# Exclusive backward recurrence, values in place and a new slot table in the first attention of a four-stage kernel

## The chip, the cores and the metric

The kernel runs on one core of a Trainium2 chip. The metric is the device time of one execution in microseconds (us), from start to end of the program; lower is better. The engines are PE (matmul), DVE (vector), ACT (scalar activation), POOL (GpSimd, which here also issues the software DMAs) and SP (which issues the loads).

## The reference

Four residual stages on x of shape (4, 256, 256), with a side input k of the same shape that is also v in the recurrences:

```
x = x + attn0(wkv(x, k, k, w0, u0))     # queries, keys and values are one projection, RMS-normed three ways (gains g1, g2, g3)
x = x + ffn0(wkv(x, k, k, w1, u1))      # fp8 quantised linear
x = x + attn1(wkv(x, k, k, w2, u2))     # rotary, block mask, softmax
x = x + ffn1(wkv(x, k, k, w3, u3))      # ternary weights, int8 rows

wkv: ek = exp(min(k, 30)); ekv = ek * v; euk = exp(min(u + k, 30))
     df, nf = forward scans  s = s * decay + (ek | ekv)
     db, nb = backward scans s = s * decay + (ek | ekv)
     sigmoid(x) * (nf + nb - ekv + euk * v) / (df + db - ek + euk) * f(time)
attn0: att = q k^T / 4;  score = softmax(att, rows) + softmax(att, columns);  (score v) W
```

A backward scan holds its own token, as the forward one does, so one of them is subtracted again.

## The kernel before, in words

Tensors lie channel-major: 128 partitions, and per batch b (of 4) a segment of 512 columns, two halves of 256 tokens. There are 16 recurrence steps n = 4l + b, one for each stage l and batch b. A step is: ACT `prepare(n)` writes exp(k + u) into `mid` and the decays into `DT`; DVE `inputs(n)` makes `mid` = (min(exp(k+u)) - ek, that times v), and for l = 0 also `vf`, `ek` and `ekv` of the batch; DVE runs two forward scans (`ahead`, L656) into `fwd` and two backward ones (`behind`, L662) into `bwd`; then the sum fwd + mid + bwd is formed. Steps 0 and 1 (`EARLY = 2`) form it by four DVE additions each (`summed`, L670 and L672); later ones by two accumulating DMAs issued on POOL (`fwd<-mid`, L307, then `fwd<-bwd`, L310). ACT `wkv(n)` takes the reciprocal of the denominator by Ln and Exp, and DVE `gate(n)` (L631) multiplies. The tiles form a ring of three.

The first attention (l = 0) runs in slots p = 0 to 40, written out by hand: each engine has one in-order queue, and a loop over p says what it issues in slot p. Slot p < 32 handles head pair p % 8 of batch p // 8: PE `scores0(p)`, ACT exponentials (an even slot: one instruction of 1024 columns, L490; an odd slot: four of 256 with row sums, L498), DVE `sums` (L759) in odd slots, and in even ones `v_over_sums` (L767, L771) and `group_out` (L782, L787); PE `values0` and `turn_rows` in odd ones. Between them lie the preparations of the next batch: DVE `gated(0, b)` (L689), PE `project0` (L1041), ACT Square (L444), DVE sum of squares (L694), ACT rs = 1/sqrt (L449, L451), DVE `normed` (L702) into `kp`, POOL `v_rows` (L317: `vt` = kp * g3), PE `turn` (transposes, L1053), ACT `kT_copy` (L458, L459), DVE `low_parts` (L712, L714); and those of the batch before: PE `turn_y` (L1097), ACT `yT_copy` (L465), PE `project_out` (L1105), DVE `residual` (L719). With j = p % 8, the next batch is gated at j = 0, projected at 1, squared and normed at 2, turned at 4, copied at 5, and its low parts are made at 6. `PM`, one pair of PSUM banks, carries projection, turned rows and outputs in turn. Recurrence steps 2 to 9 have `inputs` at p = 0, 4, ..., 28, `ahead` one slot later, `behind` two, ACT `wkv` six and `gate` seven.

What follows (the fp8 layer, the second attention in slots of its own with recurrence steps 10 to 15, the last feed-forward) is issued as before by the change.

Of the kernel before, what the change touches and what calls it, by code (L numbers as in the profile page):

```python
# [47 lines left out]
    "cond_sum", "cond_tanh", "decay_exp", "ek_raw", "ekv_done", "decay_ready", "decay_edge", "prep_done",  # L48
# [7 lines left out]
    "proj0_done", "sq0_done", "ss0_done", "rs0_done", "k0_done", "v0_done", "ktr0_done", "kT0_done", "qT0_done",  # L56
# [15 lines left out]
def build(nc, xT_d, kT_d, vec_d, cond_d, gains_d, gcol_d, attn0_d, ffn0_d, bias0_d, attn1_d, w1_d, w2_d,  # L72
          ident_d, rope_d, out_d):
    ctx = ExitStack()
    with ctx:
# [33 lines left out]
        gains = sb("gains", [P, 3, D])  # L109
# [5 lines left out]
        gcol = sb("gcol", [P, 3])  # L115
# [13 lines left out]
        rsum = sb("rsum", [P, 2, 4, TT])  # L129
        rrec = sb("rrec", [P, 4, 4, TT])  # L130
# [34 lines left out]
        w1f = ek[:, :]  # L165
        w2f = ekv[:, :]
# [22 lines left out]

        def wkv_at(n):  # L190
            return n // B, n % B, n % RING


        EARLY = 2
        WKV0 = {4 * i: EARLY + i for i in range(PAIRS)}
# [21 lines left out]
        SLOTS0 = B * PAIRS + 9  # L217

# [75 lines left out]
        def _(pool):  # L294
# [42 lines left out]
            pool.wait_ge(S["gains_done"], 1)  # L337
            v_rows(0)
            for p in range(B * PAIRS):
                if p % PAIRS == 4 and p // PAIRS + 1 < B:  # L340
                    v_rows(p // PAIRS + 1)
                for n in steps0(p, 0):
                    wkv(n)
# [3 lines left out]
            pool.wait_ge(S["v0_done"], B)  # L347
# [3 lines left out]
            nc.gpsimd.memset(vt[:, :, :, D:2 * D], 1.0).then_inc(S["v_ones"], 1)  # L351
# [20 lines left out]
        def _(act):  # L372
# [63 lines left out]
            prepare(2)  # L436

            def rms(b):
# [5 lines left out]
                nc.scalar.activation(sq, PM[:, 0, :], ACT.Square).then_inc(S["sq0_done"], 1)  # L444
                act.wait_ge(S["ss0_done"], b + 1)
# [15 lines left out]
            def yT_copy(b, turned, used, done):  # L461
                act.wait_ge(S[turned], b + 1)
                if b >= 1:
                    act.wait_ge(S[used], b)
                nc.scalar.activation(yT[:], PM[:, 1, :].rearrange("p (h t) -> p h t", h=HALF),  # L465
                                     ACT.Copy).then_inc(S[done], 1)
# [7 lines left out]

            rms(0)
            wkv(1)
            act.wait_ge(S["gains_done"], 1)
            kT_copy(0)
            for p in range(SLOTS0):
                b, j = divmod(p, PAIRS)  # L480
                for n in steps0(p, 6):
                    wkv(n)
                for n in steps0(p, -1):
                    prepare(n)
                if p < B * PAIRS:
# [6 lines left out]
                    else:  # L492
# [3 lines left out]
                        for i in range(2):  # L496
                            for v in range(TT):
                                nc.scalar.activation(E[:, p % 4, i, v * T:(v + 1) * T], PS[:, 2 + i, v * T:(v + 1) * T],  # L498
                                                     ACT.Exp, bias=negc[:], scale=escale[:],
                                                     accum_out=rsum[:, q % 2, 2 + i, v:v + 1]).then_inc(S["e0_done"], 1)  # L500
                if p % 2 == 0 and 0 <= p // 2 - 2 < B * CH:
                    rows_copy(p // 2 - 2, "pv0_done", "turned0_done", "rows0_done")
                if j == 2 and b + 1 < B:
                    rms(b + 1)
                if j == 5 and b + 1 < B:
                    kT_copy(b + 1)
                if j == 7 and 1 <= b <= B:
                    yT_copy(b - 1, "ytr0_done", "out0_done", "yT0_done")
# [44 lines left out]
            for p in SLOTS1:  # L553
# [62 lines left out]
        def _(dve):  # L616
# [17 lines left out]
            def inputs(n):  # L634

                l, b, r = wkv_at(n)
                if l == 0:
                    dve.wait_ge(S["ek_raw"], b + 1)
                    dve.wait_ge(S["decay_ready"], 1)
                    link(nc.vector.tensor_scalar(vf[:, seg(b)], kT[:, seg(b)], fb[:, b:b + 1], None, ALU.mult))  # L640
                    link(nc.vector.tensor_scalar(ek[:, seg(b)], ek[:, seg(b)], EXP30, None, ALU.min))
                    nc.vector.tensor_tensor(ekv[:, seg(b)], ek[:, seg(b)], vf[:, seg(b)],
                                            ALU.mult).then_inc(S["ekv_done"], 1)
# [4 lines left out]
                nc.vector.tensor_tensor(mid[:, r, 1], mid[:, r, 0], vf[:, seg(b)], ALU.mult).then_inc(S["mv_done"], 1)  # L648
                if n >= RING:
# [3 lines left out]
            def ahead(n, i):  # L653
                l, b, r = wkv_at(n)
                src = (ek, ekv)[i]
                nc.vector.tensor_tensor_scan(fwd[:, r, i], DT[n % 2][:, 0:SEG], src[:, seg(b)], 0.0, ALU.mult,  # L656
                                             ALU.add).then_inc(S["scan_done"], 1)
# [16 lines left out]
            def wkv(steps, p):  # L674

                for n in steps(p, 0):
                    inputs(n)
# [14 lines left out]
            def normed(b):  # L692
                dve.wait_ge(S["sq0_done"], b + 1)
                nc.vector.tensor_reduce(ss[:], sq.rearrange("p (h d) -> p h d", d=D), AX, ALU.add).then_inc(S["ss0_done"], 1)  # L694
                dve.wait_ge(S["rs0_done"], 2 * b + 2)
                dve.wait_ge(S["pads_set"], 3)
                if b >= 2:
                    dve.wait_ge(S["ktr0_done"], b - 1)
                    dve.wait_ge(S["v0_done"], b - 1)

# [42 lines left out]
            nc.vector.tensor_scalar(gains[:, 2], gains[:, 2], 1 / UP, None, ALU.mult).then_inc(S["gains_done"], 1)  # L743
            inputs(1)
            ahead(1, 0)
            behind(1, 0)
            normed(0)
            summed(1, 0, "den_early")
            ahead(1, 1)
            behind(1, 1)  # L750
            low_parts(0)
            summed(1, 1, "num_early")
            gate(1)

            def sums(p):
# [3 lines left out]
                ins = nc.vector.tensor_reduce(rsum[:, q % 2, 0:2, :],  # L759
# [3 lines left out]
            def v_over_sums(q):  # L763
# [4 lines left out]
                if c == 0:  # L768
                    dve.wait_ge(S["v0_done"], b + 1)
                rows = vt[:, b % 2].rearrange("p (v h) e -> p v h e", v=TT)[:, :, 4 * c:4 * c + 4, :]  # L770
                nc.vector.tensor_tensor(rows[:, :, :, D:2 * D], rows[:, :, :, 0:D],  # L771
                                        rrec[:, q % 4].rearrange("p g v -> p v g")[:, :, :, None]
                                        .broadcast_to([P, TT, 4, D]), ALU.mult).then_inc(S["vcols_done"], 1)

            def group_out(q):
# [29 lines left out]
            for p in range(SLOTS0):  # L805
                b, j = divmod(p, PAIRS)
                if j == 6 and b + 1 < B:
                    low_parts(b + 1)
# [10 lines left out]
                if j == 0 and b + 1 < B:  # L819
                    gated(0, b + 1)  # L820
                if j == 2 and b + 1 < B:
# [591 lines left out]
```

## Time and profile before

| | us |
|---|---|
| runs of the kernel before | 412.5, 415.94 (median 414.22) |
| the profiled execution, its own time | 414.54 |
| its span, first to last instruction | 412.7 |
| DVE busy | 296.2 (72%) |
| PE busy | 271.3 (66%) |
| ACT busy | 208.1 (50%) |
| POOL busy | 39.1 (9%) |

The span is 1.84 us below the execution's own time; what is between them lies before the first and after the last instruction. Busy shares are means over the whole span. The first attention ends at about 166 us with the residual of its last batch. A row of a timeline gives start, length, engine, line, operation and, in brackets, the idle time before it and who ended it; lengths overlap by about 0.1 us where an instruction is followed directly by another, so that the step from start to start is what counts in a full queue.

### The profile page before, as it was taken

How to read it: one execution, taken by the hardware profiler on the slowest of the kernel's cores; microseconds unless marked ns; L12 is line 12 of the kernel's file. 1: busy time of each engine (PE TensorE's matmuls, PEld its weight loads, DVE VectorE, ACT ScalarE, POOL GpSimd, SP SyncE). 2: the span in 40 equal slices, each digit the busy share in tenths (PEclk: the TensorE clock that was granted, in tenths of full speed). 3: DMA queues.
4: the chain of work that ended last, by engine and by line, in shares of the span. 5: the costliest groups of instructions: out<-in, count | busy, mean ns of one | idle time of the engine just before them, and what ended most of it. 6: DMA issues, size and time to landing. Idle time of an engine off the chain costs nothing.

```text
span 412.7 us, 5220 instructions
## 1 busy us (share of the span) xinstructions
PE 271.3 (66%) x1867; PEld 154.4 (37%) x1867; DVE 296.2 (72%) x536; ACT 208.1 (50%) x422; POOL 39.1 (9%) x61
## 2 busy tenths in 40 slices
PE   0143747537539567637866777979897997976745
PEld 0122313214314224315422345536464553633633
DVE  3998999899798986774498788774657337055761
ACT  5615695866875954352342327614466344231631
POOL 3110120210210113000010101110000000000000
PEclk9999855958957958995775689778799698595996
DMA  7100235346244352005023523483000000000001
GB/s 229 64 0 1 53 57 96 59 77 173 52 76 78 60 100 46 1 1 103 0 51 57 109 39 68 87 239 67 0 2 2 0 2 0 2 0 2 25 25 52
DMA packets 8089, 22.22 MB, mean 54 GB/s; under 512 B 1536, under 2 KB 2944, under 8 KB 7680
## 3 DMA queue, kind: packets, MB, share of 16 engines
q0 software_dynamic: 4032, 14.68, 18.9%
q1 hardware_dynamic: 4032, 7.21, 5.2%
q8 instruction: 15, 0.25, 0.2%
q14 instruction: 10, 0.08, 0.1%
HBM read 6.16 MB, written 1.05 MB: 17 GB/s over the span
## 4 chain that ended last, share of the span: by engine, by line
DVE 37%; PE 35%; issue 12%; ACT 10%; DMA 4%; POOL 0%; DVEq 0%; ACTq 0%; POOLq 0%
DVE fwd L656 5%; PE PS L1222 5%; PE PM L1105 4%; PE PS L1112 4%; PE PM L1053 3%; PE PO L1238 3%; PE PM L1166 3%; DVE kp L885 3%; DVE bwd L662 2%; PE PM L1175 2%; DMA fwd<-mid 2%; DMA fwd<-bwd 2%; ACT E L498 2%; DVE rsum L759 2%; PE PS L1284 2%
## 5 line engine op out<-in xcount | busy, mean ns | idle before, releaser
L885 DVE TENSOR_REDUCE kp<-PS 128x2 f32<-128x256 f32 x64 | 32.3, 550 | 18.1 <-PE PS L1199 18.0
L576 ACT ACTIVATE E<-PS 128x384 f32<-128x384 f32 x64 | 27.8, 488 | 32.3 <-PE PS L1222 32.3
L1112 PE MATMUL PS<-identb 128*128 128x512 bf16 x86 | 32.5, 468 | 16.5 <-ACT E L576 8.7
L498 ACT ACTIVATE E<-PS,negc,escale 128x256 f32<-128x256 f32 x64 | 35.2, 569 | 6.9 <-PE PS L1067 6.9
L1053 PE MATMUL PM<-ident,kp 128*128 128x128 f32 x128 | 24.4, 353 | 13.9 <-DVE kp L702 8.6
L1080 PE MATMUL PO<-E,vt 128*32 128x256 f32 x256 | 24.5, 518 | 12.0 <-DVE ytok L787 9.2
L1088 PE MATMUL PO<-ident,yc 128*128 128x128 f32 x64 | 16.9, 354 | 20.4 <-ACT yc L473 20.3
L490 ACT ACTIVATE E<-PS,negc,escale 128x1024 f32<-128x1024 f32 x16 | 19.2, 1201 | 20.5 <-PE PS L1067 20.5
L1067 PE MATMUL PS<-TP 32*128 32x256 f16 x256 | 20.2, 335 | 9.9 <-DVE TP L714 6.1
L1053 PEld LDWEIGHTS PM<-ident,kp 128*128 128x128 f32 x128 | 19.4, 182 | 19.0 <-issue 9.0
L1041 PE MATMUL PM<-w,sg 128*128 128x256 f32 x32 | 12.2, 545 | 21.0 <-DVE sg L689 21.0
L414 ACT ACTIVATE fwd<-fwd,lnmin 128x512 f32<-128x512 f32 x16 | 11.7, 734 | 26.1 <-DMA fwd<-bwd 22.5
L307 POOL DMA_DIRECT2D fwd<-mid x14 | 12.2, 873 | 133.6 <-DVE fwd L656 133.6
L1166 PE MATMUL PM<-G,sg 128*128 128x512 f32 x32 | 19.7, 773 | 3.9 <-ACT TP L602 2.1
L719 DVE TENSOR_TENSOR xT<-PM,xT 128x512 f32<-128x512 f32 x8 | 5.5, 692 | 20.3 <-PE PM L1105 20.3
L759 DVE TENSOR_REDUCE rsum<-E 128x4 f32<-128x1024 f32 x16 | 19.3, 1206 | 0.4 <-ACT E L490 0.4
L656 DVE TENSOR_TENSOR_SCAN fwd<-DT,ek 128x512 f32<-128x512 f32 x16 | 19.5, 1216 | 0.0
L662 DVE TENSOR_TENSOR_SCAN bwd<-DT,ek 128x512 f32<-128x512 f32 x16 | 19.4, 1213 | 0.0
L656 DVE TENSOR_TENSOR_SCAN fwd<-DT,ekv 128x512 f32<-128x512 f32 x16 | 19.2, 1201 | 0.0
L662 DVE TENSOR_TENSOR_SCAN bwd<-DT,ekv 128x512 f32<-128x512 f32 x16 | 19.2, 1199 | 0.0
L310 POOL DMA_DIRECT2D fwd<-bwd x14 | 12.1, 861 | 73.0 <-DVE bwd L662 44.4
L1088 PEld LDWEIGHTS PO<-ident,yc 128*128 128x128 f32 x64 | 7.6, 164 | 28.6 <-ACT yc L473 25.7
(179 smaller groups left out, 614.9 us busy)
## 6 DMA issues: line engine op xcount, KB each, us to landing
fwd<-mid POOLq DMA_DIRECT2D x14, 512.0 KB, 4.6
fwd<-bwd POOLq DMA_DIRECT2D x14, 512.0 KB, 4.5
kT<-in_kT SPq DMA_DIRECT2D x4, 256.0 KB, 4.4
xT<-in_xT SPq DMA_DIRECT2D x4, 256.0 KB, 5.8
G<-in_attn SPq DMA_DIRECT2D x1, 1024.0 KB, 5.0
ek<-in_w SPq DMA_DIRECT2D x1, 1024.0 KB, 5.2
ekv<-in_w SPq DMA_DIRECT2D x1, 1024.0 KB, 9.2
out<-mid SPq DMA_DIRECT2D x8, 128.0 KB, 1.7
```

The lines of the kernel that those rows point to most:

```text
L498: nc.scalar.activation(E[:, p % 4, i, v * T:(v + 1) * T], PS[:, 2 + i, v * T:(v + 1) * T], ACT.Exp, bias=negc[:], scale=escale[:], accum_o ...
L576: nc.scalar.activation(E[:, p % 4, i, 0:384], PS[:, i, 0:384], ACT.Exp, scale=QSCALE).then_inc(S["e1_done"], 1)
L656: nc.vector.tensor_tensor_scan(fwd[:, r, i], DT[n % 2][:, 0:SEG], src[:, seg(b)], 0.0, ALU.mult, ALU.add).then_inc(S["scan_done"], 1)
L662: nc.vector.tensor_tensor_scan(bwd[:, r, i][:, ::-1], DT[n % 2][:, 1:SEG + 1][:, ::-1], src[:, seg(b)][:, ::-1], 0.0, ALU.mult, ALU.add).t ...
L759: ins = nc.vector.tensor_reduce(rsum[:, q % 2, 0:2, :], E[:, p % 4].rearrange("p i (v t) -> p i v t", v=TT), AX, ALU.add)
L885: nc.vector.tensor_reduce(kp[:, b % 2, u * H + 2 * j:u * H + 2 * j + 2, D], PS[:, at0:at0 + 2, lo:hi], AX, ALU.max, negate=True).then_inc( ...
L1053: ins = nc.tensor.transpose(PM[:, c // 2, at:at + P], src.rearrange("p g s -> p (g s)"), ident[:])
L1080: ins = nc.tensor.matmul(PO[SLOT * g:SLOT * (g + 1), q % 2, 0:T], vt[:, b % 2, v * H + 4 * c + g, :], E[:, (2 * q + g // 2) % 4, g % 2, v ...
L1088: ins = nc.tensor.transpose(PO[:, q % 2, T + u * P:T + (u + 1) * P], yc[:, q % 2, u * P:(u + 1) * P], ident[:])
L1112: nc.tensor.matmul(bank, identb[:], identb[:, None, :].broadcast_to([P, 4, P]), start=True, stop=True)
L1166: ins = nc.tensor.matmul(PM[:, u, :], sg[:, seg(b, k * T + u * P, P)], w1a[:, k, 0:2, :].rearrange("p n c -> p (n c)"), start=(k == 0), st ...
L1222: ins = nc.tensor.matmul(PS[:, i, 2 * v * P:2 * P + v * P], k[r:r + ROWS, c, v * P:(v + 1) * P], q[r:r + ROWS, c, v * P:2 * P], start=True ...
```

## The change

1. `behind` scans (state + src) * decay over inputs shifted by one column, so that the backward sum leaves out its own token. `ek` and `ekv` get a zero column between batches for that (two memsets on POOL). The subtraction of `ek` from `mid` goes: `scalar_tensor_tensor` becomes `tensor_scalar` (min) in all 16 steps.
2. `vf` of batches 1 to 3 is made by ACT instead of DVE.
3. `v_rows` on POOL goes; `v_over_sums` and `values0` read and write the rows of `kp` in place. g3 is applied as the scale of `yT_copy`. The ones in `vt` are set early on POOL. `normed(b)` waits for the values of batch b - 2 instead, and `v_over_sums` for the turn of its batch.
4. `EARLY` becomes 1: step 1 is summed by two POOL DMAs, its `wkv` on ACT and its `gate` on DVE move to slot 2, and `inputs(2)` moves ahead of `low_parts(0)`.
5. The preparations of each batch get slots of their own; sum of squares and `normed` are split.
6. `rsum` and `rrec` are laid out with the tile index outside.

```
-        EARLY = 2
-        WKV0 = {4 * i: EARLY + i for i in range(PAIRS)}
+        EARLY = 1
+        WKV0 = {4 * i: 2 + i for i in range(PAIRS)}
+        GATED0 = (None, 2, 7, 15)
+        PROJ0 = (None, 2, 8, 16)
+        RMS0 = (None, 3, 9, 17)
+        NORMED0 = (None, 4, 10, 18)
+        TURN0 = (None, 5, 11, 19)
+        COPY0 = (None, 6, 12, 20)
+        LOW0 = (None, 6, 13, 21)
+        TURN_Y0 = (14, 22, 30, 37)
+        PROJ_OUT0 = (15, 23, 31, 38)
+        RESIDUAL0 = (16, 24, 32, 40)
...
             # POOL
+            for tile in (ek, ekv):
+                nc.gpsimd.memset(tile[:, 0:N + B + 1:SEG + 1], 0.0).then_inc(S["ek_edge"], 1)
...
-            v_rows(0)
+            nc.gpsimd.memset(vt[:, :, :, D:2 * D], 1.0).then_inc(S["v_ones"], 1)
+            for n in range(EARLY, min(WKV0.values())):
+                wkv(n)
...
             # ACT
             wkv(0)
             prepare(2)
+            for b in range(1, B):
+                nc.scalar.activation(vf[:, seg(b)], kT[:, seg(b)], ACT.Copy, scale=fb[:, b:b + 1]).then_inc(S["vf_done"], 1)
...
             rms(0)
-            wkv(1)
...
+                if p == 2:
+                    wkv(1)
...
             # DVE, inputs(n)
-                nc.vector.scalar_tensor_tensor(mid[:, r, 0], mid[:, r, 0], EXP30, ek[:, seg(b)], ALU.min,
-                                               ALU.subtract).then_inc(S["m_done"], 1)
+                nc.vector.tensor_scalar(mid[:, r, 0], mid[:, r, 0], EXP30, None, ALU.min).then_inc(S["m_done"], 1)
...
             # DVE, behind(n, i)
-                nc.vector.tensor_tensor_scan(bwd[:, r, i][:, ::-1], DT[n % 2][:, 1:SEG + 1][:, ::-1],
-                                             src[:, seg(b)][:, ::-1], 0.0, ALU.mult,
-                                             ALU.add).then_inc(S["scan_done"], 1)
+                nc.vector.tensor_tensor_scan(bwd[:, r, i][:, ::-1], src[:, padded(b, 1)][:, ::-1],
+                                             DT[n % 2][:, 1:SEG + 1][:, ::-1], 0.0, ALU.add,
+                                             ALU.mult).then_inc(S["scan_done"], 1)
...
             # DVE, before the slots
             inputs(1)
-            ahead(1, 0)
+            for i in range(2):
+                ahead(1, i)
+            squares(0)
             behind(1, 0)
             normed(0)
-            summed(1, 0, "den_early")
-            ahead(1, 1)
             behind(1, 1)
+            inputs(2)
             low_parts(0)
-            summed(1, 1, "num_early")
-            gate(1)
...
             # DVE, slot p, in this order: low_parts, sums, v_over_sums, group_out, then
+                if p == 2:
+                    gate(1)
                 for n in steps0(p, 7):
                     gate(n)
+                for bb in due(GATED0, p):
+                    gated(0, bb)
+                for bb in due(RESIDUAL0, p):
+                    residual("out0_done", bb + 1, 0, bb)
                 wkv(steps0, p)
+                for bb in due(RMS0, p):
+                    squares(bb)
+                for bb in due(NORMED0, p):
+                    normed(bb)
```

## Rows read from the trace of the kernel before

**Rows 1.** Windows: length, busy PE, PEld, DVE, ACT, POOL, granted clock, DMA share, GB/s.

```profile
42.00:68.50 26.50, 14.55 (x133) 6.80 (x135) 25.47 (x39) 19.59 (x47) 4.92 (x5) 0.61 0.37 70
68.50:98.70 30.20, 18.31 (x150) 9.77 (x154) 27.38 (x41) 21.04 (x52) 4.77 (x5) 0.72 0.37 70
...
181.00:412.70 231.70, 176.51 (x1168) 103.32 (x1168) 143.21 (x292) 92.40 (x159) 10.64 (x14) 0.78 0.19 42
```

**Rows 2.** Waits of DVE from 0 to 160 us: total, times, longest.

```profile
DVE xT L719 <- PE PM L1105: 3.9, 2, 2.6
DVE ss L694 <- ACT kp L444: 2.9, 2, 1.7
DVE kp L702 <- ACT rs L451: 2.6, 4, 0.7
DVE ytok L787 <- PE PM L1097: 1.4, 2, 0.7
```

**Rows 3.** DVE groups by form, 0 to 160 us: busy, mean ns, idle before.

```profile
L759 DVE TENSOR_REDUCE rsum<-E 128x4 f32<-128x1024 f32 x16 | 19.3, 1206 | 0.4 <-ACT E L490 0.4
...
L662 DVE TENSOR_TENSOR_SCAN bwd<-DT,ek 128x512 f32<-128x512 f32 x10 | 12.1, 1212 | 0.0
...
L631 DVE SCALAR_TENSOR_TENSOR G<-fwd 128x512 f32<-128x512 f32 x10 | 10.0, 996 | 0.5 <-ACT fwd L416 0.3
...
L645 DVE SCALAR_TENSOR_TENSOR mid<-mid,ek 128x512 f32<-128x512 f32 x10 | 6.8, 684 | 0.1
...
L670 DVE TENSOR_TENSOR fwd<-fwd,bwd 128x512 f32<-128x512 f32 x4 | 2.7, 687 | 0.1
...
L672 DVE TENSOR_TENSOR fwd<-fwd,mid 128x512 f32<-128x512 f32 x4 | 3.7, 931 | 0.1
...
L640 DVE TENSOR_SCALAR vf<-kT,fb 128x512 f32<-128x512 f32 x4 | 1.9, 482 | 0.7 <-POOL fb L327 0.7
L641 DVE TENSOR_SCALAR ek<-ek 128x512 f32<-128x512 f32 x4 | 1.8, 438 | 0.1
```

**Rows 4.** Timelines of POOL and DVE, one collision: start, length, instruction.

```profile
81.44 1.60 POOL L317 TENSOR_TENSOR vt<-kp,gains 128x512 f32<-128x512 f32 x1
...
81.36 2.24 DVE L631 SCALAR_TENSOR_TENSOR G<-fwd 128x512 f32<-128x512 f32 x1
```

**Rows 5.** Timeline of DVE: the low parts of batch 2, in slot 14.

```profile
89.18 1.25 DVE L712 SCALAR_TENSOR_TENSOR TP<-TP,gcol,PM 128x1024 f16<-128x1024 f16 x1
```

**Rows 6.** Timeline of PE: two projections, scores, two turns.

```profile
39.18 3.78 PE L1041 MATMUL PM<-w,sg 128*128 128x256 f32 x8 [1.86 <-DVE sg L689]
...
48.43 1.97 PE L1053 MATMUL PM<-ident,kp 128*128 128x128 f32 x8 [0.92 <-DVE kp L702]
...
78.14 1.09 PE L1053 MATMUL PM<-ident,kp 128*128 128x128 f32 x8 [1.17 <-DVE kp L702]
...
102.21 1.99 PE L1041 MATMUL PM<-w,sg 128*128 128x256 f32 x8
104.14 0.64 PE L1067 MATMUL PS<-TP 32*128 32x256 f16 x16
```

**Rows 7.** Timeline of ACT, slots 10 and 13.

```profile
74.83 0.60 ACT L444 ACTIVATE kp<-PM 128x512 f32<-128x512 f32 x1
...
83.67 1.05 ACT L458 ACTIVATE TP<-PM 128x1024 f16<-128x1024 f32 x1
84.58 1.15 ACT L459 ACTIVATE TP<-PM,gq 128x1024 f16<-128x1024 f32 x1
```

**Rows 8.** The page's groups: the two forms of exponential on ACT.

```profile
L498 ACT ACTIVATE E<-PS,negc,escale 128x256 f32<-128x256 f32 x64 | 35.2, 569 | 6.9 <-PE PS L1067 6.9
...
L490 ACT ACTIVATE E<-PS,negc,escale 128x1024 f32<-128x1024 f32 x16 | 19.2, 1201 | 20.5 <-PE PS L1067 20.5
```

**Rows 9.** The chain that ended last, end of the first attention.

```profile
148.43 4.52 DMA fwd<-mid
153.23 4.50 DMA fwd<-bwd
```

More of the change, by code:

```diff
@@ L128, in build @@
         vt = sb("vt", [P, 3, TT * H, 2 * D])
-        rsum = sb("rsum", [P, 2, 4, TT])
-        rrec = sb("rrec", [P, 4, 4, TT])
+        rsum = sb("rsum", [P, 2, TT, 4])
+        rrec = sb("rrec", [P, 4, TT, 4])
         ytmp = sb("ytmp", [P, TT, 4, D])
@@ L459, in kT_copy, with yT_copy @@
                 nc.scalar.activation(qhigh[b % 2], rows, ACT.Copy, scale=gq[:]).then_inc(S["kT0_done"], 1)
-            def yT_copy(b, turned, used, done):
+            def yT_copy(b, turned, used, done, scale=1.0):
                 act.wait_ge(S[turned], b + 1)
@@ L465, in yT_copy @@
                 nc.scalar.activation(yT[:], PM[:, 1, :].rearrange("p (h t) -> p h t", h=HALF),
-                                     ACT.Copy).then_inc(S[done], 1)
+                                     ACT.Copy, scale=scale).then_inc(S[done], 1)
             def rows_copy(q, ready, used, done):
@@ L676, in wkv @@
                 for n in steps(p, 0):
-                    inputs(n)
+                    if n != 2:
+                        inputs(n)
                 for n in steps(p, 1):
@@ L806, in _ @@
                 b, j = divmod(p, PAIRS)
-                if j == 6 and b + 1 < B:
-                    low_parts(b + 1)
+                for bb in due(LOW0, p):
+                    low_parts(bb)
                 if p == (B - 1) * PAIRS + 1:
@@ L818, in _ @@
                     group_out(p // 2 - 3)
-                if j == 0 and b + 1 < B:
-                    gated(0, b + 1)
-                if j == 2 and b + 1 < B:
-                    normed(b + 1)
-                if j == 0 and b >= 2:
-                    residual("out0_done", b - 1, 0, b - 2)
+                if p == 2:
+                    gate(1)
                 for n in steps0(p, 7):
                     gate(n)
+                for bb in due(GATED0, p):
+                    gated(0, bb)
+                for bb in due(RESIDUAL0, p):
+                    residual("out0_done", bb + 1, 0, bb)
                 wkv(steps0, p)
+                for bb in due(RMS0, p):
+                    squares(bb)
+                for bb in due(NORMED0, p):
+                    normed(bb)
                 if p == 2:
@@ L1124, in _ @@
                     values0((p - 3) // 2)
-                if j == 1 and b + 1 < B:
-                    project0(b + 1)
-                if j == 4 and b + 1 < B:
-                    turn(b + 1, 0, "ktr0_done", [("k0_done", b + 2)] + ([("x_done", b - 1)] if b >= 2 else []))
-                if j == 6 and 1 <= b <= B:
-                    turn_y(b - 1, "ytr0_done", [("y0_done", CH * b), ("qT0_done", 2 * min(b + 2, B))])
-                if j == 7 and 1 <= b <= B:
-                    project_out(w0[:, 1], "yT0_done", b, "out0_done")
+                for bb in due(PROJ0, p):
+                    project0(bb)
+                for bb in due(TURN0, p):
+                    turn(bb, 0, "ktr0_done", [("k0_done", bb + 1)] + ([("x_done", bb - 2)] if bb >= 3 else []))
+                for bb in due(TURN_Y0, p):
+                    turn_y(bb, "ytr0_done", [("y0_done", CH * (bb + 1)), ("qT0_done", 2 * min(bb + 3, B))])
+                for bb in due(PROJ_OUT0, p):
+                    project_out(w0[:, 1], "yT0_done", bb + 1, "out0_done")
                 if p == (B - 1) * PAIRS:
```

102 lines of the change are left out of this document (49 added, 53 removed).

## The prediction

> **What bounds the kernel now.** I read the windows by stage first. Between 42 and 68.5 us DVE is busy for 25.5 of 26.5 us, in the next 30.2 us for 27.4, while PE and ACT have a quarter and more of their time free; from 181 us on DVE has 143 of 232 us, and PE leads [rows 1]. So up to about 158 us the time is DVE's queue plus its waits, and nearly every microsecond taken from that queue counts; after it only what stands in the chain counts. The waits of DVE up to 160 us come next: few, and most of them belong to the steps that the change moves: 2.9 us for ACT's Square, 2.6 for its rs, 1.4 for the turned outputs, 3.9 for the projected outputs [rows 2]. Third, the groups by form: the gate has a mean of 996 ns where other instructions on two inputs of that size have 684 to 687, and the last addition of the early steps 931 [rows 3]. The timeline shows why: the gate at 81.36 us takes 2.24 us while POOL forms `vt` beside it, in 1.60 us [rows 4]. The chain ends this stage with the two accumulating DMAs of step 9, which start when DVE has done its forward scans [rows 9]. So the gain of the stage is what DVE has gained when it gets there, at slot 29; work on DVE behind that point is not part of the sum.
>
> **What leaves DVE's queue before slot 29.** All of it by rows 2 and 3.
> - Step 1's additions: two of L670 and two of L672, 4 x 0.69 = 2.75 us, and one of them met POOL: the four of L672 average 0.93, so 4 x 0.24 = 0.97 more. Together 3.7.
> - `vf` of three batches: 3 x 0.48 = 1.4. ACT pays some 0.6 each, in its wait for the first projection; nothing is queued there that is late.
> - `mid` without its subtraction: the new form is that of L641, 0.44 against 0.68. Steps 0 to 8, 9 x 0.24 = 2.2.
> - Collisions with POOL: ten gates above the undisturbed 0.69, 10 x 0.31 = 3.1. No computing of POOL is left in the slots, so this goes whole.
> - Waits: rs 2.6 (the sum of squares is now two scans or one slot ahead of `normed`), Square 2.9, turned outputs 1.4 (`turn_y` stood behind `low_parts` of slot 14, which is now in slot 13), and of the projected outputs the first, 3.9 - 2.6 = 1.3, for the same reason. Together 8.2. About 1.1 more is the first `low_parts` waiting for ACT, which stood behind `wkv(1)`; that ACT work leaves its place too.
>
> Sum 19.7 us, if nothing came in their place.
>
> **What comes in their place.** Here I replayed the queues slot by slot with the old lengths, and found five new waits of DVE.
> 1. Before the slots. DVE has lost 3.7 us of filler, so it reaches `low_parts(0)` about 0.8 us before ACT has copied, and then has nothing until the first exponential is through: scores about 1.0 and L490 1.2 [rows 8], with hand-overs 2.4 us. Sum 3.2, nearly certain.
> 2. Batch 1, Square. It is gated in slot 2, behind the gate of step 1, some 41.4 us. The projection is slow there now: 3.78 us [rows 6]. PE then owes the scores of slot 3 (1.0), ACT four exponentials of 0.57 less overlap (2.2, rows 8) and Square (0.6, rows 7): squares at 49.1. DVE has two scans of 1.13 from start to start, 0.9 of its cast and weight maximum and one `sums` in between, and stands from 45.7 on: 3.4 us.
> 3. Batches 1 to 3, `low_parts`. Before, batch 2 was turned from 78.14 and its low parts began at 89.18, with no wait [rows 5, 6]: 11 us. Now two of those slots are gone. PE turns in 1.1 to 1.95 us, then must do the scores of slot 12 (0.6 to 1.0), ACT their exponential (1.1), a row copy (0.3) and the two copies (0.9 + 1.1, rows 7): 5.2 to 6.5 us. DVE has in that time one `sums` 1.1, one gate 0.6, the small ones of slot 12 (1.0) and two inputs 1.1, that is 3.8. Wait 1.4 to 2.7 for batch 2 and for batch 3; for batch 1, with 3.4 us of work, 1.7 to 3.0.
> 4. Batch 2, Square: from the gating on, projection 2.0 to 3.8, scores 0.64 to 1.0, exponentials 2.2, Square 0.6: 5.5 to 7.6 against 5.4 of DVE's own (small ones 1.0, inputs 1.1, `sums` 1.1, two scans 2.3). With the queueing of slot 8 I take 0.8 to 2.2.
> 5. Batch 3, Square: the same with a residual of 0.6 more on DVE, and the projection behind `project_out`, so fast: 0 to 1.0.
>
> Low ends 3.2 + 3.4 + 4.5 + 0.8 + 0 = 11.9; high ends 3.2 + 3.4 + 8.4 + 2.2 + 1.0 = 18.2. The ends differ by PE's level. The projection at 39.18 took 3.78 us and that at 102.21 took 1.99; turns took 1.97 and 1.09 [rows 6], a ratio of nearly 2, and the granted clock of these windows is 0.61 and 0.72 [rows 1], a mix of the levels of 1.2 and 2.4 GHz. PE idles ahead of the projection of batch 2 and of every turn, which speaks for the slow price; it has just worked ahead of batch 3's. I take the middle, 15.0 us. Gain at slot 29: 19.7 - 15.0 = 4.7, and step 9's `mid` 0.24: 4.9.
>
> By the Trainium skill (TensorE: Matmul & The Clock Gate, The HAM clock gate) PE runs at 1.2 GHz after idling and reaches 2.4 GHz only in sustained work. That rule speaks against a table that puts a wait ahead of each projection and turn: by it the high ends hold and the gain is 19.7 - 18.2 + 0.2 = 1.7 us; it is the second case below. The trace bears it out in part: the turn at 78.14 was fast although PE had idled for 1.17 us in front of it.
>
> **The edits with no term.** The two edge memsets and the ones of `vt` fall into POOL's idle time before its first DMA. Step 1's DMAs take 4.5 us each [rows 9] and a hand-over, about 34.7 us at the end, where ACT wants the sum at 38.4; behind them on POOL waits only step 2, whose scans end later. `gate(1)` on DVE waits for ACT `wkv(1)` at 40.0 and DVE is there at 40.2; were it 2 us later, all of slot 2 would stand. `normed(b)`'s wait for the values of batch b - 2 is met about 4 us ahead; `v_over_sums`'s for the turn long ahead. The layout of `rsum` is 0 (same elements). The scale of `yT_copy` costs up to 0.1 as for L459 against L458 [rows 7]. No trace of before shows a scan that adds first; the nearest rows are the scans, 1.21 us [rows 3], with two dependent operations per element either way: I take 0 and price the other under the rivals.
>
> **After the first attention** six more `mid` lose 0.24 each. Only those in the chain count, the first at the start of the second attention among them; where PE leads nothing does. Bounds 0 and 1.4; I take 0.8. POOL's shorter tail is hidden.
>
> Sum: 4.9 + 0.8 = 5.7. From the profiled execution's 414.54 that gives 408.8; that execution stands 0.3 above the median of 414.22, so 408.5, 1.4% faster. One measurement of this kernel tells about 2% from no change.
>
> **The rivals.**
> - *Forecast*, middle prices: 406 to 411. Chance 0.50.
> - *PE slow in every batch*: gain 19.7 - 18.2 + 0.2 + 0.8 = 2.5, so 411.7. For it: waits ahead of each; against: the fast turns at 78.14. Chance 0.20.
> - *The new waits are mostly absent*, because ACT or PE reach the copies ahead of what I replayed and only items 1 and 2 stay: 19.7 - 6.6 + 0.2 + 0.8 = 14.1, so 400.1. For it: PE and ACT have a quarter of their time free [rows 1]; against: items 3 and 4 are chains through three queues, not a matter of load. Chance 0.22, with what lies between it and the forecast (400 to 406).
> - *Slower: the backward scan with the addition first.* Place: L662, 20 instructions before 158 us, all in DVE's queue. If its loop took one more cycle per element, a half of what the present 1.21 us for 512 elements has, it would be 0.5 us each, 10 us, and 12 more after, some 3 of those 6 us in the chain: 408.5 + 13 = 421.5, and above 422.5 if more of the later ones stand in the chain. It decides from 0.3 us per scan on (20 x 0.3 = 6, the whole gain). Against: both operations are already chained through the element before. Chance 0.05.
> - *The change does not do what it says*: without POOL's work the gates still stall, since the DMAs' issues on POOL cause it. Then 3.1 + 1.0 are not gained: 412.6. Against: the gates without `vt` beside them are at 0.69 and the issues do lie in their time. Chance 0.03.
>
> **How the numbers follow.** The likeliest is the forecast, 408.5. The range takes in the slow case (411.7) with a microsecond of spread, and reaches 402 of the fast one: 402 to 412.5. Faster by over 2% means below 405.9: all of the third case, and a little of the forecast: 0.26. Slower by over 2% means above 422.5: a part of the scan's case: 0.04. Within 2%: 0.70.
>
> **What would show it.** POOL without a tensor operation in the slots; all gates at 0.69; L662's successor at 1.2; the new `mid` at 0.44. DVE idle about 2.4 us before the first `sums`, 3 before the second sum of squares, and 1.5 to 3 before each later `low_parts`, released by ACT's copy; no idle time before `normed`. The first DMA of step 9 at 143.4 instead of 148.4 us. The prediction is wrong if `low_parts` shows no wait (then near 400 to 404), or if the waits of Square and copies are each above 3 us (then 412 and more), or if the part behind 160 us changes by over 2 us.

## The result, and the profile after

The changed kernel took 419.55 us (median of 11 runs, 417.14 to 421.17), the kernel before 415.63 beside it (median of 10 runs); the ratio is 1.013, 95% interval 1.0093 to 1.0166. The ratio compares means and leaves out the two runs of the kernel before, 419.43 and 419.93 us, that fell in a slower state of the chip (the mean of its other eight is 414.3), so it can't be formed from the two medians. The change is slower by 1.3%, where 1.4% faster was forecast; the time lies outside the stated range. The profiled execution of after took 416.17 us, less than any of the eleven, with a span of 414.4: behind the first attention it happened to be short, as the end of the experiments shows. There is one trace of this kernel.

The forward scans of step 9 are the landmark of the prediction. On DVE's timeline, before and after:

```profile
145.56 1.22 DVE L656 TENSOR_TENSOR_SCAN fwd<-DT,ek 128x512 f32<-128x512 f32 x1
...
150.82 1.21 DVE L671 TENSOR_TENSOR_SCAN fwd<-DT,ek 128x512 f32<-128x512 f32 x1
```

They begin 5.26 us later instead of 4.9 earlier. 5.26 us is 1.3% of the whole: the loss lies ahead of this point. The timeline of DVE in the first 25 us, before:

```profile
8.66 0.69 DVE L645 SCALAR_TENSOR_TENSOR mid<-mid,ek 128x512 f32<-128x512 f32 x1
...
18.38 0.69 DVE L689 SCALAR_TENSOR_TENSOR sg<-sg,G 128x512 f32<-128x512 f32 x1
```

DVE and POOL in the same stretch, after:

```profile
8.62 4.54 DVE L659 TENSOR_SCALAR mid<-mid 128x512 f32<-128x512 f32 x1
13.19 0.69 DVE L661 TENSOR_TENSOR mid<-mid,vf 128x512 f32<-128x512 f32 x1
...
22.19 0.69 DVE L705 SCALAR_TENSOR_TENSOR sg<-sg,G 128x512 f32<-128x512 f32 x1
```

```profile
7.87 1.80 POOL L342 MEMSET kp<- 128x2048 f32 x1
9.61 1.80 POOL L343 MEMSET kp<- 128x2048 f32 x1
11.35 0.20 POOL L344 MEMSET ones<- 128x128 f32 x1
11.50 1.37 POOL L345 MEMSET vt<- 128x1536 f32 x1
```

The first `mid`, an instruction that everywhere else takes 0.42 us, takes 4.54. It ends 0.29 us after the last of POOL's memsets. The first segment is gated at 22.19 us, 3.8 later than before. The waits of DVE from 0 to 160 us of after stand against [rows 2]:

```profile
DVE TP L729 <- ACT TP L468: 9.2, 4, 3.1
...
DVE ss L710 <- ACT kp L451: 5.5, 3, 3.5
DVE rsum L775 <- ACT E L501: 2.4, 1, 2.4
DVE kp L719 <- ACT rs L460: 2.0, 1, 2.0
DVE rrec L783 <- ACT E L509: 1.5, 2, 1.0
...
DVE sg L705 <- DVE G L642: 0.5, 1, 0.5
DVE xT L736 <- PE PM L1124: 0.3, 1, 0.3
```

In the windows by stage (the columns of [rows 1]), DVE is busy for 76% from 42 to 73 us, where the kernel before had it full (25.47 of 26.5 us). In the second window below it has 25.61 of 32.3 us, against 27.52 in the same stretch of the kernel before:

```profile
42.00:73.00 31.00, 16.35 (x116) 8.48 (x116) 23.57 (x34) 20.81 (x50) 3.42 (x4) 0.72 0.28 56
...
102.30:134.60 32.30, 20.04 (x165) 10.99 (x164) 25.61 (x42) 23.16 (x56) 3.18 (x4) 0.77 0.45 98
```

In the list of waits, the copies (TP) and Square (ss) have become the great waits, as item 3 and items 2, 4 and 5 of the prediction said; the waits for turned outputs are gone, that for rs is a single one of 2.0 us where there were four of 0.65. The groups by form against [rows 3]:

```profile
L677 DVE TENSOR_TENSOR_SCAN bwd<-ek,DT 128x512 f32<-128x512 f32 x10 | 12.1, 1213 | 0.0
...
L659 DVE TENSOR_SCALAR mid<-mid 128x512 f32<-128x512 f32 x10 | 8.3, 830 | 0.1
...
L642 DVE SCALAR_TENSOR_TENSOR G<-fwd 128x512 f32<-128x512 f32 x9 | 6.1, 683 | 0.1
```

The scan that adds first has its old 1.21 us, and the nine gates have a mean of 0.68: none of the long gates is left. The mean of `mid`, 830 ns, is nine of 0.42 and one of 4.54. The last new thing is around 102 us, on the page's chain, SP's timeline and ACT's:

```profile
97.40 4.36 DMA fwd<-mid
102.04 10.04 DMA fwd<-bwd
112.11 0.73 ACT fwd L419
```

```profile
102.39 0.33 SPq L295 DMA_DIRECT2D G<-in_attn  x1
```

```profile
112.11 0.72 ACT L419 ACTIVATE fwd<-fwd,lnmin 128x512 f32<-128x512 f32 x1 [2.67 <-DMA fwd<-bwd]
...
115.09 0.23 ACT L460 ACTIVATE rs<-rs 128x32 f32<-128x32 f32 x1
```

The backward accumulation of step 5 is issued at 102.04 and lands after 10.04 us, where that of the kernel before took 4.7; at 102.39, right behind the gating of batch 3, SP starts the 1 MB load of the second attention's weights. ACT stands for 2.67 us, and everything behind it in its queue, rs of batch 3 too, is late.

### The profile page after: what moved, and what is told of

It reads as the page before. It is cut to its first block, busy times and chain, and to the rows that moved or that the text cites. A ratio compares the mean times of both kernels' runs of the same rounds, so it can differ in the third digit from the quotient of the medians.

```text
span 414.4 us, 5212 instructions
## 1 busy us (share of the span) xinstructions
PE 274.5 (66%) x1867; PEld 156.2 (38%) x1867; DVE 288.1 (70%) x529; ACT 210.1 (51%) x425; POOL 35.3 (9%) x61
## 4 chain that ended last, share of the span: by engine, by line
PE 35%; DVE 32%; issue 11%; ACT 11%; DMA 10%; POOL 0%; DVEq 0%; ACTq 0%; POOLq 0%
DMA fwd<-bwd 6%; DMA fwd<-mid 5%; PE PS L1241 4%; DVE fwd L671 4%; PE PM L1072 4%; PE PM L1185 3%; PE PS L1131 3%; DVE kp L904 3%; PE PM L1124 3%; PE PO L1257 3%; DVE bwd L677 2%; PE PM L1194 2%; PE PS L1303 2%; PE PM L1060 2%; DVE mid L659 2%
## 5 line engine op out<-in xcount | busy, mean ns | idle before, releaser
L904 DVE TENSOR_REDUCE kp<-PS 128x2 f32<-128x256 f32 x64 | 32.3, 550 | 17.3 <-PE PS L1218 17.2
L509 ACT ACTIVATE E<-PS,negc,escale 128x256 f32<-128x256 f32 x64 | 35.2, 568 | 10.5 <-PE PS L1086 10.5
L1099 PE MATMUL PO<-E,kp 128*32 128x256 f32 x256 | 25.5, 535 | 7.8 <-DVE ytok L802 7.8
L1086 PE MATMUL PS<-TP 32*128 32x256 f16 x256 | 22.1, 333 | 7.7 <-DVE TP L731 4.8
L419 ACT ACTIVATE fwd<-fwd,lnmin 128x512 f32<-128x512 f32 x16 | 11.7, 729 | 26.5 <-DMA fwd<-bwd 23.7
L1060 PEld LDWEIGHTS PM<-w,sg 128*128 128x128 f32 x32 | 9.0, 296 | 32.3 <-DVE sg L705 30.4
L677 DVE TENSOR_TENSOR_SCAN bwd<-ek,DT 128x512 f32<-128x512 f32 x16 | 19.4, 1214 | 0.0
L677 DVE TENSOR_TENSOR_SCAN bwd<-ekv,DT 128x512 f32<-128x512 f32 x16 | 19.2, 1200 | 0.0
```

Of the source, the lines that this page charges most:

```text
L677: nc.vector.tensor_tensor_scan(bwd[:, r, i][:, ::-1], src[:, padded(b, 1)][:, ::-1], DT[n % 2][:, 1:SEG + 1][:, ::-1], 0.0, ALU.add, ALU.m ...
L904: nc.vector.tensor_reduce(kp[:, b % 2, u * H + 2 * j:u * H + 2 * j + 2, D], PS[:, at0:at0 + 2, lo:hi], AX, ALU.max, negate=True).then_inc( ...
L1060: ins = nc.tensor.matmul(PM[:, 0, u * C:(u + 1) * C], sg[:, seg(b, k * T + u * P, P)], w0[:, 0, k, :], start=(k == 0), stop=(k == HALF - 1))
L1086: ins = nc.tensor.matmul(PS[:, 2 * (p % 2) + i, u * T:(u + 1) * T], khl[b % 2][r:r + SLOT, c, u * P:(u + 1) * P], q[b % 2][r:r + SLOT, c, ...
L1099: ins = nc.tensor.matmul(PO[SLOT * g:SLOT * (g + 1), q % 2, 0:T], kp[:, b % 2, v * H + 4 * c + g, :], E[:, (2 * q + g // 2) % 4, g % 2, v ...
```

## The experiments

Each trace is read at the same landmark. "Scans 9" is the start of step 9's forward scans on DVE's timeline, in one execution; the ratio is against runs of the kernel before taken beside each kernel.

| kernel | scans 9, us | median us | ratio, 95% interval |
|---|---|---|---|
| before | 145.56 | 415.63 | 1 |
| the change | 150.82 | 419.55 | 1.013 (1.0093 to 1.0166) |
| e1 memsets later | 145.08 | 414.52 | 1.0004 (0.9969 to 1.0038) |
| e2 part 1 alone | 146.20 (second trace) | 412.68 | 0.993 (0.9897 to 0.9963) |
| e3 load later | 148.78 | 415.77 | 1.0026 (0.9992 to 1.0059) |
| e4 low parts later | 145.28 | 413.13 | 0.9949 (0.9906 to 0.9992) |
| e5 all three | 141.71 | 408.11 | 0.9835 (0.9784 to 0.9886) |
| e6 values in place alone | 141.43 | 408.27 | 0.9856 (0.9792 to 0.9921) |
| e7 parts 1, 2, 3, 6, old slots | 137.93 | 402.03 | 0.9687 (0.9656 to 0.9718) |
| e8 first `mid` with two inputs | 147.58 | 414.68 | 0.9991 (0.9962 to 1.0021) |
| e9 chain spread | 138.20 | 404.9 | 0.9746 (0.9698 to 0.9794) |
| e10 e7 with step 1 by DMA | 138.87 | 407.86 | 0.981 (0.9749 to 0.9871) |

The landmark has a spread of its own. The two traces of e2, one program, place it at 149.25 and 146.20 us, and e1 and e8, which remove one and the same cause, at 145.08 and 147.58. A shift of 2 or 3 us in one trace is therefore read only together with the waits that came or went. e5, e6, e7, e9 and e10 have four runs each.

**e1, POOL's memsets later.** In the changed kernel:

```diff
+            pool.wait_ge(S["mv_done"], 1)
             nc.gpsimd.memset(kp[:, 0], 0.0)
```

> The changed kernel, with POOL's memsets of kp, ones and vt held until DVE has made step 0's mid (they began at 7.87 us). Theory (the first mid, now a one-input instruction, is blocked while POOL writes its memsets): the first mid takes 0.45 us instead of 4.54, the first gated segment comes about 3.8 to 4.1 us earlier (near 18.2 instead of 22.19), and the whole follows: ratio to the kernel before about 1.003 instead of 1.013. Rival (the first mid waits for something else that the profile books to it, such as ACT's writing of mid or of DT, or is slow because its code is new): it stays at 4.5 us and the ratio at 1.013.

```profile
8.68 0.43 DVE L660 TENSOR_SCALAR mid<-mid 128x512 f32<-128x512 f32 x1
...
18.14 0.69 DVE L706 SCALAR_TENSOR_TENSOR sg<-sg,G 128x512 f32<-128x512 f32 x1
```

0.43 us, and the segment is gated at 18.14, 4.05 us earlier. The rival falls: nothing but POOL's work was moved. Scans 9 come 5.7 us earlier, more than the 4.1 of the cause (the other waits are some 1.3 us shorter in this trace), and the whole loses its 1.3%.

**e8, the same instruction in another form.** POOL's memsets stay beside it:

```diff
-  nc.vector.tensor_scalar(mid[:, r, 0], mid[:, r, 0], EXP30, None, ALU.min)
+  # n == 0 alone
+  nc.vector.scalar_tensor_tensor(mid[:, r, 0], mid[:, r, 0], EXP30, mid[:, r, 0], ALU.min, ALU.min)
```

> The changed kernel with step 0's mid alone written as a two-input instruction (min with 30's exponential, then min with itself: the same values), POOL's memsets where the change has them. Theory (the one-input form, which runs at twice the rate, is held while POOL writes; the two-input form is not): this mid takes 0.69 us with the memsets beside it, the first segment is gated at about 18.4 instead of 22.19 us, ratio about 1.001 as with the memsets moved. Rival (any instruction at this place is held, by data or by a queue): it stays at 4.5 us, 1.013.

```profile
8.95 0.69 DVE L660 SCALAR_TENSOR_TENSOR mid<-mid 128x512 f32<-128x512 f32 x1
...
18.68 0.69 DVE L710 SCALAR_TENSOR_TENSOR sg<-sg,G 128x512 f32<-128x512 f32 x1
```

```profile
8.20 1.80 POOL L342 MEMSET kp<- 128x2048 f32 x1
9.95 1.80 POOL L343 MEMSET kp<- 128x2048 f32 x1
...
11.84 1.38 POOL L345 MEMSET vt<- 128x1536 f32 x1
```

0.69 us, with memsets running ahead of it, beside it and behind it. So it is the form of the instruction together with POOL's memsets that costs 4.1 us, neither alone. Scans 9 come 3.2 us earlier here and the ratio is 0.9991, as expected; the other waits are some 0.7 us longer than in after.

**e2 and e2b, part 1 alone in the kernel before** (padded `ek` and `ekv` with their edge memsets), of which the core is:

```diff
-  scalar_tensor_tensor(mid[:, r, 0], mid[:, r, 0], EXP30, ek[:, seg(b)], ALU.min, ALU.subtract)
+  tensor_scalar(mid[:, r, 0], mid[:, r, 0], EXP30, None, ALU.min)
-  tensor_tensor_scan(bwd..., DT..., src[:, seg(b)][:, ::-1], 0.0, ALU.mult, ALU.add)
+  tensor_tensor_scan(bwd..., src[:, padded(b, 1)][:, ::-1], DT..., 0.0, ALU.add, ALU.mult)
```

> The kernel before with part 1 of the change alone: zero columns in ek and ekv, the backward scan that adds first, mid without its subtraction. Theory of the blocked mid: step 0's mid takes about 4.5 us, the nine mid of steps 1 to 9 take 0.43 instead of 0.68, so the start of step 9's forward scans is 4.1 - 8 x 0.24 = about 2 us later than at 145.56, and the ratio about 1.005; the scans stay at 1.20 to 1.22 us. Rival (the new scan form or the shifted columns cost time, or the first mid is slow only together with the other parts): scans above 1.3 us, or first mid at 0.5 us and the whole faster by 2 us.

> The kernel before with part 1 alone, once more for its trace. Theory: the first mid ends when POOL's last memset has ended, about 11.9 us (3.2 us long, since the memset of vt, 1.4 us, is not there yet), and step 9's forward scans start within 1.5 us of 145.56. Rival: they start near 149, as in the first trace of this kernel.

The first trace is of an execution of 418.14 us, 5.5 above its kernel's median; `mid` takes 3.22 us in it and scans 9 stand at 149.25. The second (one execution, 410.6 us) gives:

```profile
8.67 3.22 DVE L650 TENSOR_SCALAR mid<-mid 128x512 f32<-128x512 f32 x1
11.92 0.69 DVE L652 TENSOR_TENSOR mid<-mid,vf 128x512 f32<-128x512 f32 x1
```

```profile
7.92 1.80 POOL L339 MEMSET kp<- 128x2048 f32 x1
9.66 1.80 POOL L340 MEMSET kp<- 128x2048 f32 x1
11.41 0.20 POOL L341 MEMSET ones<- 128x128 f32 x1
```

The memset of `vt` is not there, and `mid` takes 1.3 us less, not the 4.5 us that e2 expected: its end follows POOL's last memset by 0.29 us in after and by 0.28 here. Scans 9 stand at 146.20, within 1.5 us of the kernel before as e2b expected; the first trace, 3.7 later, does not. The whole did not follow: 0.993 was measured where 1.005 was expected. In the second trace the part behind step 10's `mid` takes 227.1 us against 232.0 before, but by the last paragraph of this section that part varies without the change; why the mean of the runs is lower is open.

**e3, the load later.** In the changed kernel:

```diff
             sp.wait_ge(S["a_done"], B)
+            sp.wait_ge(S["qT0_done"], 2 * B)
             sp.dma_start(w1a, attn1_d)
```

> The changed kernel, with SP's 1 MB load of the second attention's weights held until the low parts of batch 3 are made (about 126 us) instead of following the last gated segment of the first attention (102.4 us). Theory (the load, now a slot earlier, shares the DMA engines with step 5's backward accumulation, which lands after 10.0 us instead of 4.4, and ACT stands behind it): that DMA lands in about 4.5 us, ACT's wait of 2.67 us at 112 and DVE's of 1.99 us for rs at 115.4 go, step 9's forward scans start about 2 to 2.5 us earlier, ratio about 1.007. Rival (rs is late because of PE's scores or of ACT's own load): DVE's wait of 1.99 us stays and nothing moves, 1.013.

```profile
DVE TP L730 <- ACT TP L469: 9.8, 4, 3.1
...
DVE rrec L784 <- ACT E L510: 0.3, 1, 0.3
```

Step 5's backward accumulation, issued at 102.85 us, lands after 4.4 us. The wait for rs is gone, that for the exponentials fell from 1.5 to 0.3 (and this one stands behind scans 9), scans 9 come 2.04 us earlier, ratio 1.0026 where 1.007 was expected. The theory holds in its place, by the landing and the two waits; its size, 2.04 us, is within what two traces differ by, and the ratio fell further.

The other traces bear out what makes the collision. The load was issued 0.35 us behind this accumulation in e1 and e8 too, and it landed after 10.0 and 10.1 us, with waits for rs of 3.1 and 3.3 us. In the kernel before the load came 2.75 us behind it (98.81 against 96.06), in e4 1.8 (99.10 against 97.31), and it landed after 4.7 in both. So it is the load's start right behind the accumulation's that costs, and the change brought the two together. How the load holds it up, by shared DMA engines as e3 supposes or in another way, no run separates.

**e4, low parts later.**

```diff
-        LOW0 = (None, 6, 13, 21)
+        LOW0 = (None, 7, 14, 22)
```

> The changed kernel with low_parts of batches 1, 2 and 3 in slots 7, 14 and 22 instead of 6, 13 and 21; nothing else. Theory (DVE waits at low_parts because it reaches it 2 to 3 us before ACT has copied, work of its own being queued behind): the waits of 3.10, 2.12 and 2.88 us go, waits of some 0.7 us twice for the turned outputs come back, step 9's forward scans start 5 to 6 us earlier, ratio about 1.000. Rival (the chain through PE and ACT has the same length and the wait only moves to the next thing that DVE needs of them): the same total of DVE waits, no shift, 1.013.

```profile
DVE ss L710 <- ACT kp L451: 6.2, 3, 3.5
DVE xT L736 <- PE PM L1124: 6.0, 3, 2.9
...
DVE ytok L802 <- PE PM L1116: 1.4, 2, 0.7
DVE TP L729 <- ACT TP L468: 1.1, 1, 1.1
```

The waits of 8.1 us for the copies of batches 1 to 3 are gone, and the one ahead of the slots (1.1) stays; scans 9 moved by 5.54. The rival, no shift, falls, but it had half a point: up to scans 9, waits for turned outputs (1.4), projected outputs (3.1 instead of 0.3), even exponentials (1.7 more) and batch 2's Square (2.26 instead of 1.53) came back, 6.6 us in all. What makes the balance is that the waits of e3's cause, 2.0 for rs and 1.5 for the exponentials, went as well: in e4 the load starts 1.8 us behind step 5's accumulation, not 0.35, and does not hold it up (see e3). The ratio of 0.9949, below the expected 1.000, fits that.

**e5, the three repairs together** (the diffs of e1, e3 and e4).

> The changed kernel with all three repairs: POOL's memsets behind step 0's mid, the 1 MB load behind the low parts of batch 3, low_parts in slots 7, 14 and 22. If the three causes (blocked mid, shared DMA engines, waits for the copies) are separate, their shifts of step 9's forward scans (5.7, 2.0 and 5.5 us) nearly add: start near 139 instead of 150.82 us, ratio about 0.983 to 0.988. Rival (they overlap, since each only gives DVE time to reach the next wait): start near 143 to 145, ratio about 0.995.

141.71: the shifts of 5.7, 2.0 and 5.5 sum to 13.3, of which 9.1 came. They overlap: e4 had already removed e3's collision, so its 2.0 us are counted twice. The ratio is in the expected place.

**e6, values in place alone, in the kernel before.** `v_rows` and its waits go, `v_over_sums` and `values0` use `kp`, `yT_copy` takes g3 as its scale:

```diff
-            v_rows(0)
-                rows = vt[:, b % 2].rearrange(...)
+                rows = kp[:, b % 2, 0:TT * H].rearrange(...)
-  matmul(PO[...], vt[:, b % 2, v * H + 4 * c + g, :], E[...])
+  matmul(PO[...], kp[:, b % 2, v * H + 4 * c + g, :], E[...])
```

> The kernel before with part 3 alone: no v_rows on POOL, values read and written in kp, g3 as scale of yT_copy. Theory (POOL's tensor_tensor of 1.6 us holds up DVE's two-input instructions): the gates at 81 and 113 take 0.69 instead of 2.24 us, the addition at 28.7 0.69 instead of 1.65, step 9's forward scans start 4 to 4.5 us earlier than 145.56, ratio about 0.990. Rival (the stalls belong to POOL's DMA issues, or the time falls into waits): gates stay at 2.2 us, or the start moves by under 2 us, ratio 0.997.

```profile
L617 DVE SCALAR_TENSOR_TENSOR G<-fwd 128x512 f32<-128x512 f32 x10 | 6.8, 684 | 2.1 <-ACT fwd L402 1.9
```

The gates went from a mean of 996 to 684 ns, scans 9 came 4.13 us earlier, ratio 0.9856. The gates give what the prediction booked for them (10 x 0.31), and the additions of L672, now at their undisturbed length, the other 0.97.

**e7, all but the slot table and step 1.** The changed kernel with both late starts of e1 and e3, step 1's additions, `wkv(1)` and `gate(1)` back in their old places, and:

```diff
+        EARLY = 2
+        GATED0, PROJ0, RMS0, SQ0 = (None, 0, 8, 16), (None, 1, 9, 17), (None, 2, 10, 18), (None, 2, 10, 18)
+        NORMED0, TURN0 = (None, 2, 10, 18), (None, 4, 12, 20)
+        COPY0, LOW0 = (None, 5, 13, 21), (None, 6, 14, 22)
...
+                for bb in due(SQ0, p):
+                    squares(bb)
                 wkv(steps0, p)
```

> Parts 1, 2, 3 and 6 of the change with the old slots and step 1 summed by DVE as before; POOL's memsets behind step 0's mid and the load behind the low parts. Theory (the slot table and the moved step 1 cost more than they give): step 9's forward scans start near 136 to 138 us, against 145.56 before, ratio about 0.980 to 0.985; DVE waits for Square about 1.2 and 1.7 us remain, no wait at low_parts beyond the first. Rival (the table is worth its waits, since it frees those of Square, rs and turned outputs): start at 141 or later, no better than the kernel with three repairs.

```profile
DVE xT L737 <- PE PM L1125: 5.7, 3, 2.4
DVE ss L711 <- ACT kp L454: 5.0, 3, 2.6
DVE ytok L805 <- PE PM L1117: 1.4, 2, 0.7
DVE TP L730 <- ACT TP L471: 1.3, 2, 1.1
```

137.93 us, 7.6 earlier than before, and 402.03 us with four runs between 402.01 and 402.14: the fastest kernel of the study, 3.1% under the kernel before; 1.5 to 2% was expected. Waits of 5.0 us for Square are left where 2.9 were expected: 0.65, 2.58 and 1.74 for batches 1 to 3. Against e5, which has e1's and e3's late starts too and keeps the table and step 1 by DMA, scans 9 are 3.8 us earlier and the intervals of the ratios do not touch.

**e9, gate, projection and Square one slot ahead of e7's.**

```diff
-        GATED0, PROJ0, RMS0 = (None, 0, 8, 16), (None, 1, 9, 17), (None, 2, 10, 18)
+        GATED0, PROJ0, RMS0 = (None, 0, 7, 15), (None, 1, 8, 16), (None, 2, 9, 17)
```

> As the kernel of parts 1, 2, 3 and 6 with old slots, but batches 2 and 3 are gated in slots 7 and 15, projected in 8 and 16 and squared by ACT in 9 and 17, one slot ahead of DVE's sum of squares in 10 and 18; turn, copy and low parts stay in 12 to 14 and 20 to 22. Theory (a table that spreads both ends of the chain leaves DVE no wait): the waits for Square of 1.2 and 1.7 us go, step 9's forward scans start 2 to 3 us earlier than with the old slots, ratio about 0.975 to 0.982. Rival (PE's projection in front of the scores of slot 9 delays ACT's exponentials as much): no shift against old slots.

```profile
DVE rrec L786 <- ACT E L511: 3.2, 4, 1.8
...
DVE ss L711 <- ACT kp L454: 0.7, 1, 0.7
```

Square is waited for 0.7 us instead of 5.0, but the exponentials of the odd slots now 3.2 instead of 0.4: PE projects ahead of the scores of slots 9 and 17. Scans 9 stand at 138.20 against e7's 137.93, as the rival said, and the theory falls.

**e10, step 1 by DMA in e7** (its scans, `wkv(1)`, `gate(1)` and `inputs(2)` stand where the change has them).

```diff
-        EARLY = 2
+        EARLY = 1
-        GATED0, PROJ0, RMS0, SQ0 = (None, 0, 8, 16), (None, 1, 9, 17), (None, 2, 10, 18), (None, 2, 10, 18)
+        GATED0, PROJ0, RMS0, SQ0 = (None, 2, 8, 16), (None, 2, 9, 17), (None, 3, 10, 18), (None, 3, 10, 18)
-        NORMED0, TURN0, COPY0, LOW0 = (None, 2, 10, 18), (None, 4, 12, 20), (None, 5, 13, 21), (None, 6, 14, 22)
+        NORMED0, TURN0, COPY0, LOW0 = (None, 4, 10, 18), (None, 5, 12, 20), (None, 6, 13, 21), (None, 7, 14, 22)
```

> As the kernel of parts 1, 2, 3 and 6 with old slots, but with step 1 summed by DMA and batch 1 gated in slot 2 as in the change; batches 2 and 3 in the old slots. Theory (the moved step 1 costs two waits of 2.4 and 3.4 us and saves four additions of 0.69 us): step 5's to 9's forward scans start 2 to 3.5 us later than in that kernel (137.93), near 140.5 us, ratio about 0.976. Rival (the saving wins once the slots behind are old): 136 us, 0.963.

```profile
DVE ss L713 <- ACT kp L454: 7.0, 3, 3.2
...
DVE rsum L778 <- ACT E L504: 3.1, 2, 2.4
```

Both new waits are there: 3.22 us for batch 1's Square, which was 0.65 in e7, and 2.38 for the first exponential. Scans 9 stand 0.94 us later, not 2 to 3.5, in a trace of the fastest of four runs that spread from 403.2 to 408.8; the ratios differ by 1.2% and their intervals do not touch. That step 1 by DMA gains nothing is shown; how much it loses is not settled. The rest of the slot table, which e5 has and e10 has not, can't be priced: their intervals overlap.

**Behind the first attention.** From step 10's `mid` to the end of the span took 232.0 us before (180.73 to 412.7), 227.8 in the trace of after (186.62 to 414.4), 229.6 in e1 and 232.5 in e4 (180.36 to 412.9), with the same work but for small parts. This spread of 4.7 us is as large as the effect, and it goes with PE's time: in these stretches PE is busy for 176.5, 173.0, 174.2 and 176.7 us with 1168 weight loads each, and what is left over is 54.9 to 55.8. So single executions can't be compared by their ends here; the landmark is the better measure, and the whole is judged only by ratios over many runs.

## Why the prediction was wrong

Its account by the same steps, from the trace of after; all in us of DVE's queue up to step 9's forward scans.

| term | predicted | measured |
|---|---|---|
| work removed, without the first `mid` | 10.4 | 10.5 (DVE busy to the landmark, 126.7 before, 116.1 after) |
| old waits removed | 9.3 | 9.0 (9.3 before, of which a wait of 0.3 for projected outputs is left) |
| first `mid` | -0.24 | +3.8 (gated at 22.19 against 18.38) |
| item 1, low parts 0 and first exponential | 3.2 | 1.08 + 2.38 = 3.5 |
| item 2, Square of batch 1 | 3.4 | 3.46 |
| item 3, low parts of batches 1 to 3 | 4.5 to 8.4 (middle 6.4) | 3.10 + 2.12 + 2.88 = 8.1 |
| item 4, Square of batch 2 | 0.8 to 2.2 | 1.53 |
| item 5, Square of batch 3 | 0 to 1.0 | 0.48 |
| rs of batch 3, two late exponentials | 0 | 1.99 + 1.5 |
| gate of step 1 before the gating | 0 | 0.53 |

**The step that failed** is the third bullet of what leaves DVE's queue: "`mid` without its subtraction. The new form is that of L641, 0.44 against 0.68. Steps 0 to 8, 9 x 0.24 = 2.2." It priced a change of form by its length alone. None of the rows of L641 ran beside a memset; step 0's `mid` runs beside 3.7 us of POOL's memsets (5.0 with that of `vt`, which the change puts right behind them), and [rows 4] had shown DVE held up beside POOL, if in a two-input instruction. e1, e2b and e8 show the cause from three sides. It accounts for 4.05 of the 10.2 us between forecast and landmark, and moving it alone brings the kernel back to 1.0004. The edits "with no term" had placed the memset of `vt` "into POOL's idle time", which asked only what POOL waits for, not whom it stops.

The Trainium skill (SBUF — State Buffer, Who interferes with whom) says that a one-input instruction in a two-port mode shuts out GpSimd and is shut out by it, while one with two SBUF inputs contends only with a GpSimd instruction that reads SBUF. The traces agree with both halves: 4.54 against 0.69 us beside memsets (after, e8), and 2.24 us for a two-input gate beside POOL's `tensor_tensor` [rows 4]. It was the rule that spoke against this change.

**The second missing term** is the load. The prediction followed the gating of batch 3 to slot 15 and did not list SP's queue, which waits on it; the waits behind it, for rs and two exponentials, are 3.5 us in after, and e3 gets back 2.0 at the landmark.

**Items 1 to 5 were right in place**, each wait with its releaser as forecast, and right in size but for item 3, where two of the three (3.10 and 2.88) stand above the slow ends of 3.0 and 2.7. The turns of batches 1 and 3 took 1.97 us at a granted clock of 0.50, the level of 1.2 GHz, that of batch 2 took 1.68 at 0.63; before, those of batches 2 and 3 had 1.09 at 1.00.

```profile
58.52 1.97 PE L1072 MATMUL PM<-ident,kp 128*128 128x128 f32 x8 [0.81 <-DVE kp L719]
```

```profile
117.39 1.97 PE L1072 MATMUL PM<-ident,kp 128*128 128x128 f32 x8
```

Together these turn -4.9 into +5.3: `mid` 4.05, item 3 1.7, rs and exponentials 3.5, the gate 0.5, item 1 0.3, that is 10.05 of 10.2. The 0.8 us booked behind the first attention can't be seen: that part varies by 4.7 us.

**The rivals.** The scan with the addition first costs nothing (1.213 against 1.212 us). The gates do stall because of `v_rows` and not because of issues (e6). "PE slow in every batch" was the nearest of them: items 1 to 5 came to 17.0 us, between its 18.2 and the forecast's 15.0. A case on the slower side with the right mechanism was missing; the one given had the wrong place.

**What the change was worth.** Values in place alone give 1.4% (e6). The slot table and step 1 by DMA together cost more than they save: with the three repairs but both kept the change gives 1.7% (e5), with both taken back, the late memsets and the late load 3.1% (e7).

## What to carry to other kernels

When an instruction changes its form and not only its length, ask beside whose work it runs: a faster one-input form may be held by whatever the other engine is writing, and its nearest row must be one with the same neighbour. When a step is moved to another slot, list every queue that waits on its semaphore, the loads' too. Two chained hand-overs through other engines need the same stretch of own work between them after the move as before; a wait that is taken out by moving a step often comes back one step later.

## What the hardware showed unexpectedly

The blocked instruction did not get in between POOL's memsets: over four of them in a row (7.87 to 12.87 us) it was held until the last had ended, over three (7.92 to 11.61, e2b) likewise. An accumulating DMA of 512 KB took 10.0 to 10.1 us, instead of 4.4 with no load near it (e3), in the three traces in which a 1 MB load was issued 0.35 us behind it (after, e1, e8), and 4.7 with the load 1.8 us (e4) or 2.75 us (before) behind it.

The profile's granted clock reads 1.00 up to 55 us of after, though the projection at 46.41 us took 3.78 us there, as long as e4's at 69.99 us with 0.50 granted, and one at 104.07 with 1.00 granted took 1.99. In this trace the figure for the first 55 us does not fit PE's speed; there the lengths of equal instructions tell the level.
